# Graph attention with residual and layer norm on 8 cores: the first chunk of x in two loads, the transposed weights on ScalarE's queue, the sums of the weights behind the first projection

## The chip, the cores and the metric

The kernel runs on the 8 cores of one Trainium2 chip. Each core computes 1024 of the 8192 output rows by itself; the cores exchange nothing. The metric is the device time in microseconds (us) of the slowest core. Times inside a trace count from the first instruction of the core that is named.

## The reference, cut to what matters

x is 8192 x 128, adj is 8192 x 8192 (zeros and ones), the weight is 128 x 128 for 4 heads of 32 features.

```python
h_prime = (x @ weight.T).reshape(n, heads, f_out)
alpha_src = jnp.sum(h_prime * att_src, axis=-1)
alpha_dst = jnp.sum(h_prime * att_dst, axis=-1)
C = alpha_src[None, :, :] + alpha_dst[:, None, :]
tau = adj_t * jnp.exp(jnp.maximum(0.2 * C, C))
att_weights = tau / tau_sum
z = jnp.einsum('mnh,nhf->mhf', adj_t * att_weights, h_prime)
x = _layernorm(x + z.reshape(n, heads * f_out) + bias)
```

## The kernel before, in words

Because exp(max(0.2 C, C)) splits into a product of a source factor and a destination factor on either side of C = 0, a core needs, for each source node and each head, a mask of the destinations for which C is above zero (fp8, made by a comparison), and products of such masks with weighted features. The 8192 source nodes are 64 tiles of 128. For each tile ScalarE and VectorE make the masks of the 4 heads (L421 and L499), VectorE keeps the edges of adj in them (L523), and TensorE multiplies (L372 and L376). That is the long middle of the kernel. An epilogue on VectorE (L621 to L661) follows.

The change touches the head of the kernel. There SyncE issues in order: the weights as they are (`w_nat`, L230), the transposed weights into the first 128 columns of `w_ext` (L231), and then x transposed in 8 chunks of 1024 nodes, each 128 partitions x 4 KB, 512 KB (L233). ScalarE's queue issues the two attention vectors (L411, L412) and then loads its activation table. VectorE spreads the attention vectors over the heads (L477, L478); TensorE multiplies them with `w_nat` (L315) into `att_psum`; VectorE copies the result into the last 8 columns of `w_ext` (L481), into `w_s16` (L482) and, repeated, into `w_rep` (L486), and takes the absolute values of the weights (L484). TensorE sums those over the partitions with a matrix of ones (`w_sums`, L318), and VectorE makes `size_w` and `slack_w` out of the sums (L490, L491), which are used only much later, in `references` (L599, L601).

After that every engine follows an order written out by hand: `PE_ORDER`, `ACT_ORDER`, `DVE_ORDER` (L40 to L43), strings of steps with a chunk or head number. On TensorE "p" is the projection of a chunk with `w_ext` (L340, 8 products of two passes each), "d" a row of destination terms, made out of `w_rep` and chunk 0 (L352, two halves of two passes each), "s" the rough source terms (L327), "t" and "b" the turning and spreading of maxima (L357, L361). On ScalarE "p" copies a projected chunk out of PSUM (L434), "d" copies a destination row (L442), "c" makes masks. On VectorE "l" is the largest absolute value of a chunk of x (L576), "t0" the copy of the source terms of chunk 0 (L539, waits for ScalarE's copy of p0), "f" and "c" are comparisons (L499), "k" keeps edges, and "m0" is the first product of features and weights (L527), which ScalarE's first `high` (L428) and all that follows wait for. Each string is a strict order: a step that waits holds up all steps behind it on its engine.

SyncE issues the loads of adj behind those of x, each into the slot of the ring that its chunk of x had, as soon as that chunk is used up (L239 to L246).

Of the kernel before, what the change touches and what calls it, by code (L numbers as in the profile page):

```python
# [14 lines left out]
P = 128  # L15
# [9 lines left out]
CHUNK = 8  # L25
# [11 lines left out]

PE_ORDER = "p0 d0 d1 d2 d3 s0 s1 s2 s3 s4 p1 s5 s6 s7 p2 p3 t p4 b p5 p6 p7".split()  # L40
ACT_ORDER = "S p0 d0 d1 d2 d3 c0 p1 c1 p2 c2 p3 E e0 p4 p5 e1 h0 p6 h1 p7 q e2 h2 e3 S c3 h3".split()
DVE_ORDER = ("l0 l1 l2 t0 l3 f0 f1 l4 f2 f3 l5 l6 c0 l7 c1 c2 a f4 k0 k1 b t1 f5 g f6 t2 w0 r1 m0 m1 w1 r2 m2 x0 t3 r3 x1 x2 "
             "w2 c3 m3 w3 k2 k3 x3 f7").split()  # L43
ROW_HEADS = (3, 2, 1, 0)
EARLY_ROUNDS = 4
# [5 lines left out]
def gat_resnorm(nc, xT, x_own, adj, w_nat_in, w_t_in, att_src, att_dst, bias, out):  # L51
# [20 lines left out]
    with ExitStack() as ctx:  # L72
# [79 lines left out]
        max_all = ps[:, 6, P:P + HEADS + 1]  # L152

        w_in = sem("w_in")
        att_in = sem("att_in")
        x_in = [sem(f"x_in{c}") for c in range(NCH)]
        own_in = sem("own_in")
# [70 lines left out]
        @block.sync  # L228
        def _(sp):
            sp.dma_start(w_nat[:, :], w_nat_in).then_inc(w_in, 16)  # L230
            sp.dma_start(w_ext[:, 0:HF], w_t_in).then_inc(w_in, 16)  # L231
            for c in range(NCH):
                sp.dma_start(x_cols[:, c, :], xT[:, c * CHUNK * P:(c + 1) * CHUNK * P]).then_inc(x_in[c], 16)  # L233

            for r in range(NR):
                slot = r * ROUND % RING
                if r < RING // ROUND:

                    sp.wait_ge(proj_psum, (r + 1) * ROUND)  # L239
# [12 lines left out]
            for k in range(NPART):
                if k < NPART - 1:
                    sp.wait_ge(norm_by_scalar, k + 1)
                else:
                    sp.wait_ge(norm_by_vector, 1)
                sp.dma_start(out[k * PART * P:(k + 1) * PART * P, :].rearrange("(t p) k -> p t k", p=P),
                             y[:, part(k), :]).then_inc(stored, 16)
            sp.wait_ge(stored, 16 * NPART)
# [50 lines left out]

        @block.tensor
        def _(pe):
            pe.wait_ge(w_in, 32)
            pe.wait_ge(att_ready, 1)
            pe.matmul(att_psum, w_nat[:, :], att_cols[:, :], start=True, stop=True).then_inc(w_psum, 1)  # L315

            pe.wait_ge(w_ready, 3)
            pe.matmul(w_sums, ones[:, :], w_abs[:, :], start=True, stop=True).then_inc(w_psum, 1)  # L318

            def rough_terms(c):  # L320
                pe.wait_ge(x_in[c], 16)
                if c == 0:

                    pe.wait_ge(w_ready, 4)
                for t in range(CHUNK):
                    place = (c * CHUNK + t) * HEADS
                    mm = pe.matmul(rough[:, place:place + HEADS], x16[:, c, t * P:(t + 1) * P], w_s16[:, :],  # L327
                                   start=True, stop=True)
                mm.then_inc(rough_psum, 1)

            def project(c):
                pe.wait_ge(x_in[c], 16)
                if c == 1:

                    pe.wait_ge(d_copied, HEADS * NH)
                if c >= 2:
                    pe.wait_ge(hs_copied, c - 1)
                for t in range(CHUNK):
                    bank, place = 3 * (c % 2) + t // PER_BANK, t % PER_BANK * EXT
                    mm = pe.matmul(ps[:, bank, place:place + EXT], x_cols[:, c, t * P:(t + 1) * P], w_ext[:, :],  # L340
                                   start=True, stop=True)
                mm.then_inc(proj_psum, 1)

            def destination_rows(k):
                if k == 0:
# [15 lines left out]
                pe.matmul(max_all, ones[0:HEADS + 1, :], diag_max[:, :], start=True, stop=True).then_inc(max_psum, 1)  # L361

            for what in PE_ORDER:
                {"s": rough_terms, "p": project, "d": destination_rows, "t": turn_largest, "b": spread_largest}[what[0]](
                    int(what[1:] or 0))

            def products(jt, t):
# [41 lines left out]
        def _(act):  # L409
            with nc.allow_non_contiguous_dma(reason="two columns of 128 values"):  # L410
                act.dma_start(att[:, 0:1], att_src.rearrange("a h (f o) -> (a h f) o", o=1)).then_inc(att_in, 16)  # L411
                act.dma_start(att[:, 1:2], att_dst.rearrange("a h (f o) -> (a h f) o", o=1)).then_inc(att_in, 16)  # L412

            def compare(i):
                if i >= RING:
# [58 lines left out]
        def _(dve):  # L474
# [2 lines left out]
            dve.tensor_scalar(att_cols[:, 0:HEADS], head_mask[:, :], att[:, 0:1], STEEP, ALU.mult, ALU.mult)  # L477
            dve.tensor_scalar(att_cols[:, HEADS:8], head_mask[:, :], att[:, 1:2], STEEP, ALU.mult, ALU.mult).then_inc(att_ready, 1)  # L478
            dve.wait_ge(w_psum, 1)
            dve.wait_ge(w_in, 32)  # L480
            dve.tensor_copy(w_ext[:, HF:EXT], att_psum).then_inc(w_ready, 1)  # L481
            dve.tensor_copy(w_s16[:, :], att_psum[:, 0:HEADS]).then_inc(w_ready, 1)  # L482
            dve.wait_ge(w_ready, 1)
            dve.tensor_reduce(w_abs[:, :], w_ext[:, 0:HF + HEADS].rearrange("p (k o) -> p k o", o=1), AX.X, ALU.max,  # L484
                              apply_absolute_value=True).then_inc(w_ready, 1)
            dve.tensor_copy(w_rep[:, :, :], att_psum[:, HEADS:8].rearrange("p (h o) -> p h o", o=1)  # L486
                            .to_broadcast([P, HEADS, P])).then_inc(w_ready, 1)

            dve.wait_ge(w_psum, 2)
            dve.tensor_reduce(size_w[:, :], w_sums[:, 0:HF].rearrange("p (h f) -> p h f", h=HEADS), AX.X, ALU.max)  # L490
            dve.tensor_scalar(slack_w[:, :], w_sums[:, HF:HF + HEADS], CUT, None, ALU.mult).then_inc(w_ready, 1)  # L491

            rows_there = set()

# [114 lines left out]

            for what in DVE_ORDER:  # L610
                {"t": terms, "r": relative, "w": weights, "m": multiply, "x": low, "c": compare, "k": keep_edges,
                 "l": largest, "f": compare_last_head, "a": maxima, "b": maxima_of_all, "g": references}[what[0]](int(what[1:] or 0))

            EPI = 8

# [88 lines left out]
```

## Time and profile before

| what | us |
|---|---|
| runs (3) | 248.19, 248.72, 248.90; median 248.72 |
| profiled execution: its time | 248.41 |
| its spans, core 0 to 7 | 246.4, 245.8, 246.7, 244.8, 245.5, 246.2, 245.8, 244.8 |
| slowest core (2): TensorE, VectorE, ScalarE busy | 223.1 (90%), 228.9 (93%), 212.9 (86%) |
| granted clock, mean of the span, cores | 0.974 to 0.984 of 2.4 GHz |

The time of the execution is 1.71 us longer than the span of its slowest core. The three busy shares are averages over a head of some 40 us, a middle in which the three engines are all full, and a tail of some 20 us.

### The profile page before, as it was taken

To read this page: it belongs to the slowest core of one execution; us is meant where nothing else is said; L and a number is where in the kernel's file an instruction comes from. 1 tells how busy PE (TensorE), PEld (TensorE's weight loads), DVE (VectorE), ACT (ScalarE), POOL (GpSimd) and SP (SyncE) were. 2 spreads that over 40 slices of the span, in tenths; PEclk is the share of its full clock that TensorE was granted. 3 is DMA by queue.
4 is the path that set the end of the run, shared out by engine and by line. 5 is a ranking of instruction groups with operands and counts; after the bars stand their busy time and mean duration, and the time that the engine had idled before them with its cause. 6 is when DMAs were issued, how large, how long until landed. Compare 5 with 4: busy or idle time off the path is not lost.

```text
span 246.7 us, 11552 instructions; the slowest of 8 cores (244.8 to 246.7 us)
## 1 busy us (share of the span) xinstructions
PE 223.1 (90%) x5335; PEld 217.2 (88%) x5335; DVE 228.9 (93%) x314; ACT 212.9 (86%) x199; POOL 19.8 (8%) x39
## 2 busy tenths in 40 slices
PE   0799884999999999999999999999999999996950
PEld 0648784999999999999999999999999999995940
DVE  1679999999999999999999999999999999995893
ACT  2078999998999999999999999999999999995011
POOL 1000005920000000000000000000000000002341
PEclk9999998999999999999999999999999999999996
DMA  5994666465656565566656656565666655500011
GB/s 93 282 327 98 206 210 212 146 173 173 180 176 179 169 187 173 184 185 181 197 168 181 176 179 175 171 175 173 177 175 181 175 175 172 164 3 3 3 47 43
DMA packets 13265, 39.75 MB, mean 161 GB/s; under 512 B 1568, under 2 KB 4000, under 8 KB 13216
## 3 DMA queue, kind: packets, MB, share of 16 engines
q1 hardware_dynamic: 12928, 39.00, 53.6%
q8 instruction: 42, 0.69, 1.2%
q14 instruction: 7, 0.06, 0.1%
q10 hardware_dynamic: 288, 0.00, 0.1%
HBM read 38.47 MB, written 0.52 MB: 158 GB/s over the span
## 4 chain that ended last, share of the span: by engine, by line
ACT 73%; DVE 8%; issue 7%; PE 6%; DMA 3%; SPq 0%; POOLq 0%; ACTq 0%; POOL 0%; DVEq 0%
ACT masks L421 67%; ACT feat L428 4%; PE ps L352 3%; DMA adj_f<-in_xT 3%; PE ps L340 2%; ACT hs L434 2%; DVE val L527 1%; DVE stats L651 1%; DVE hs L625 1%; DVE hs L628 1%; DVE hs L638 1%; DVE hs L648 1%; PE ps L372 1%; DVE hs L621 1%; ACT L456 1%
## 5 line engine op out<-in xcount | busy, mean ns | idle before, releaser
L372 PE MATMUL ps<-feat,masks 128*128 128x66 f16 x4096 | 194.1, 194 | 5.6 <-DVE feat L534 3.5
L372 PEld LDWEIGHTS ps<-feat,masks 128*128 128x128 fp8e4 x4096 | 179.9, 98 | 6.2 <-issue 3.7
L421 ACT ACTIVATE masks<-d_rows,s_all 128x1024 fp8e4<-128x1024 f32 x133 | 177.7, 1460 | 0.1
L376 PE MATMUL ps<-feat,adj_f 128*128 128x132 f16 x1024 | 145.1, 223 | 0.0
L499 DVE TENSOR_SCALAR masks<-d_rows,s_all 128x1024 fp8e4<-128x1024 f32 x123 | 97.0, 835 | 0.4 <-ACT d_rows L442 0.4
L523 DVE TENSOR_TENSOR masks<-masks,adj_f 128x1024 f32<-128x1024 f32 x64 | 76.8, 1202 | 1.3 <-issue 1.3
L376 PEld LDWEIGHTS ps<-feat,adj_f 128*128 128x128 fp8e4 x1024 | 66.4, 98 | 0.0
L340 PE MATMUL ps<-w_ext,adj_f 128*128 128x136 f32 x128 | 18.2, 303 | 3.3 <-DMA adj_f<-in_xT 1.7
L340 PEld LDWEIGHTS ps<-w_ext,adj_f 128*128 128x128 f32 x128 | 17.0, 208 | 4.0 <-DMA adj_f<-in_xT 2.0
L527 DVE TENSOR_TENSOR val<-hs,wgt_n 128x1024 f32<-128x1024 f32 x16 | 19.4, 1219 | 0.0
L534 DVE TENSOR_TENSOR feat<-val,feat 128x1024 f16<-128x1024 f32 x16 | 19.4, 1218 | 0.0
L428 ACT ACTIVATE feat<-val 128x1024 f16<-128x1024 f32 x16 | 17.3, 1080 | 1.2 <-DVE val L527 1.2
L434 ACT ACTIVATE hs<-ps 128x408 f32<-128x408 f32 (+1 forms) x24 | 9.4, 474 | 9.7 <-PE ps L340 9.7
L296 POOL TENSOR_TENSOR xb<-xb,bias_rows 128x1024 f32<-128x1024 f32 x1 | 2.4, 2369 | 175.6 <-DVE masks L523 175.6
L470 ACT ACTIVATE hs<-hs,shift,rstd 128x128 f32<-128x128 f32 x6 | 2.6, 486 | 13.7 <-POOL shift L309 13.7
L576 DVE TENSOR_REDUCE x_max<-adj_f 128x1 f32<-128x1024 f32 x8 | 9.6, 1210 | 2.0 <-DMA adj_f<-in_xT 1.9
L352 PE MATMUL ps<-adj_f,w_rep 128*128 128x512 f32 x16 | 7.6, 630 | 0.0
L352 PEld LDWEIGHTS ps<-adj_f,w_rep 128*128 128x128 f32 x16 | 3.4, 217 | 3.6 <-issue 3.6
L442 ACT ACTIVATE d_rows<-ps 128x512 f32<-128x512 f32 x8 | 4.8, 597 | 2.0 <-PE ps L352 2.0
L282 POOL TENSOR_SCALAR w_rep<-wgt 128x64 f32<-128x64 f32 (+1 forms) x4 | 3.1, 800 | 37.3 <-ACT wgt L449 37.3
L456 ACT ACT_TABLE_LOAD x3 | 3.8, 1283 | 1.8 <-PEq L696 1.7
L315 PE MATMUL ps<-att_cols,w_nat 128*128 128x8 f32 x2 | 0.6, 358 | 5.0 <-DVE att_cols L478 5.0
(61 smaller groups left out, 46.6 us busy)
## 6 DMA issues: line engine op xcount, KB each, us to landing
adj_f<-in_adj SPq DMA_DIRECT2D x64, 512.0 KB, 3.7
adj_f<-in_xT SPq DMA_DIRECT2D x8, 512.0 KB, 10.5
xb<-in_x_own SPq DMA_DIRECT2D x1, 512.0 KB, 6.5
out_rows<-hs SPq DMA_DIRECT2D x4, 128.0 KB, 1.8
w_nat<-in_w_nat SPq DMA_DIRECT2D x1, 64.0 KB, 2.5
w_ext<-in_w_t SPq DMA_DIRECT2D x1, 64.0 KB, 3.0
bias_rows<-in_bias SPq DMA_DIRECT2D x1, 64.0 KB, 7.5
att<-in_att_src ACTq DMA_DIRECT2D x1, 0.5 KB, 2.7
```

Source lines behind the costliest of these rows:

```text
L340: mm = pe.matmul(ps[:, bank, place:place + EXT], x_cols[:, c, t * P:(t + 1) * P], w_ext[:, :], start=True, stop=True)
L352: pe.matmul(ps[:, 3 + n % 3, :], w_rep[:, ROW_HEADS[k], :], x_cols[:, 0, half * BANK:(half + 1) * BANK], start=True, stop=True).then_inc(d ...
L372: pe.matmul(ps[:, t, h * HALF:(h + 1) * HALF], m_f8[:, slot, nodes, h], feat[:, jt, h, level * HALF:(level + 1) * HALF], start=jt == 0 and ...
L376: mm = pe.matmul(ps[:, t, ALONE:SUMS], a_f8[:, slot, nodes, 3], by_level[:, jt, level, 1, :, :], start=False, stop=jt == NT - 1 and level ...
L421: op = act.activation(m_f8[:, i % RING, :, h], d_rows[:, h, :], ACT.Sigmoid, bias=s_all[:, i, h:h + 1], saturate=False)
L428: act.activation(columns(tiles, 0, kind), v, ACT.Copy).then_inc(high_done, 1)
L434: op = act.activation(hs[:, c * CHUNK + first:c * CHUNK + first + n, :], ps[:, 3 * (c % 2) + b, 0:n * EXT].rearrange("p (t k) -> p t k", t ...
L499: return dve.tensor_scalar(m_f8[:, i % RING, :, h], d_rows[:, h, :], s_all[:, i, h:h + 1], 0.0, ALU.add, ALU.is_gt, saturate=False)
L523: dve.tensor_tensor(masks[:, slots, :], masks[:, slots, :], adj_f[:, slots, :], ALU.min).then_inc(masks_ready, 1)
L527: dve.tensor_tensor(v, h_of[:, tiles, :, :], wgt_n[:, kind, tiles, :].rearrange("p t (h o) -> p t h o", o=1) .to_broadcast([P, PIECE, HEAD ...
L534: dve.tensor_tensor(columns(tiles, 1, kind), v, columns(tiles, 0, kind), ALU.subtract).then_inc(rest_done, 1)
L576: dve.tensor_reduce(x_max[:, c:c + 1], x_cols[:, c, :], AX.X, ALU.max, apply_absolute_value=True).then_inc(x_maxed, 1)
```

## The change

The second load of SyncE's queue, the transposed weights, goes to ScalarE's queue behind the attention vectors, with a semaphore of its own. Chunk 0 of x is loaded by two loads of 512 nodes each (128 partitions x 2 KB), the first with a semaphore of its own; the projection of chunk 0 waits for the first half, and for the second before its fifth product. The sums of the weights are a step "z" of TensorE, behind p0 and d0, and VectorE's two instructions on them are a step "z" behind l1 and ahead of l2. VectorE fills `w_rep` before it takes the absolute values of the weights, and the semaphore counts are changed to fit.

```diff
-PE_ORDER = "p0 d0 d1 d2 d3 s0 s1 s2 s3 s4 p1 s5 s6 s7 p2 p3 t p4 b p5 p6 p7".split()
+PE_ORDER = "p0 d0 z d1 d2 d3 s0 s1 s2 s3 s4 p1 s5 s6 s7 p2 p3 t p4 b p5 p6 p7".split()
-DVE_ORDER = ("l0 l1 l2 t0 l3 f0 f1 l4 f2 f3 l5 l6 c0 l7 c1 c2 a f4 k0 k1 b t1 f5 g f6 t2 w0 r1 m0 m1 w1 r2 m2 x0 t3 r3 x1 x2 "
+DVE_ORDER = ("l0 l1 z l2 t0 l3 f0 f1 l4 f2 f3 l5 l6 c0 l7 c1 c2 a f4 k0 k1 b t1 f5 g f6 t2 w0 r1 m0 m1 w1 r2 m2 x0 t3 r3 x1 x2 "
...
             sp.dma_start(w_nat[:, :], w_nat_in).then_inc(w_in, 16)
-            sp.dma_start(w_ext[:, 0:HF], w_t_in).then_inc(w_in, 16)
-            for c in range(NCH):
+            half = CHUNK * P // 2
+            sp.dma_start(x_cols[:, 0, 0:half], xT[:, 0:half]).then_inc(first_half_in, 16)
+            sp.dma_start(x_cols[:, 0, half:2 * half], xT[:, half:2 * half]).then_inc(x_in[0], 16)
+            for c in range(1, NCH):
...
-            pe.wait_ge(w_in, 32)
+            pe.wait_ge(w_in, 16)
             pe.wait_ge(att_ready, 1)
             pe.matmul(att_psum, w_nat[:, :], att_cols[:, :], start=True, stop=True).then_inc(w_psum, 1)
-            pe.wait_ge(w_ready, 3)
-            pe.matmul(w_sums, ones[:, :], w_abs[:, :], start=True, stop=True).then_inc(w_psum, 1)
+            pe.wait_ge(w_t_there, 16)
+            pe.wait_ge(w_ready, 1)
+            def sums_of_weights(_):
+                pe.wait_ge(w_ready, 4)
+                pe.matmul(w_sums, ones[:, :], w_abs[:, :], start=True, stop=True).then_inc(w_psum, 1)
...
             def project(c):
-                pe.wait_ge(x_in[c], 16)
+                if c == 0:
+                    pe.wait_ge(first_half_in, 16)
+                else:
+                    pe.wait_ge(x_in[c], 16)
...
+                    if c == 0 and t == CHUNK // 2:
+                        pe.wait_ge(x_in[c], 16)
...
+            act.dma_start(w_ext[:, 0:HF], w_t_in).then_inc(w_t_there, 16)
...
             dve.wait_ge(w_psum, 1)
-            dve.wait_ge(w_in, 32)
             dve.tensor_copy(w_ext[:, HF:EXT], att_psum).then_inc(w_ready, 1)
             dve.tensor_copy(w_s16[:, :], att_psum[:, 0:HEADS]).then_inc(w_ready, 1)
+            dve.tensor_copy(w_rep[:, :, :], att_psum[:, HEADS:8].rearrange("p (h o) -> p h o", o=1)
+                            .to_broadcast([P, HEADS, P])).then_inc(w_ready, 1)
+            dve.wait_ge(w_t_there, 16)
             dve.wait_ge(w_ready, 1)
             dve.tensor_reduce(w_abs[:, :], w_ext[:, 0:HF + HEADS].rearrange("p (k o) -> p k o", o=1), AX.X, ALU.max,
                               apply_absolute_value=True).then_inc(w_ready, 1)
...
+            def sizes(_):
+                dve.wait_ge(w_psum, 2)
+                dve.tensor_reduce(size_w[:, :], w_sums[:, 0:HF].rearrange("p (h f) -> p h f", h=HEADS), AX.X, ALU.max)
+                dve.tensor_scalar(slack_w[:, :], w_sums[:, HF:HF + HEADS], CUT, None, ALU.mult).then_inc(w_ready, 1)
...
             def largest(c):
+                if c == 0:
+                    dve.wait_ge(first_half_in, 16)
                 dve.wait_ge(x_in[c], 16)
```

## Rows read from the trace of the kernel before

**Rows 1.** Spans of the cores (four of the eight): core, us, mean granted TensorE clock.

```profile
core 1: 245.8 us, clock 0.974
core 2: 246.7 us, clock 0.984
core 3: 244.8 us, clock 0.975
core 5: 246.2 us, clock 0.977
```

**Rows 2.** Chain that ended last, core 2: start us, us, what.

```profile
1.70 6.91 DMA adj_f<-in_xT
8.65 3.99 PE ps L340 x16
12.65 7.41 PE ps L352 x16
...
225.21 1.24 DVE masks L523
```

**Rows 3.** Timeline of core 2, first 9 us: start us, us, engine, line [idle before].

```profile
1.23 0.42 SPq L231 DMA_DIRECT2D w_ext<-in_w_t  x1
1.23 0.46 ACTq L412 DMA_DIRECT2D att<-in_att_dst  x1
...
5.58 0.17 DVE L481 COPY w_ext<-ps 128x8 f32<-128x8 f32 x1 [0.75 <-PE ps L315]
...
8.65 3.99 PE L340 MATMUL ps<-w_ext,adj_f 128*128 128x136 f32 x16 [1.72 <-DMA adj_f<-in_xT]
```

**Rows 4.** Timeline of core 3, same columns.

```profile
6.18 0.81 PE L318 MATMUL ps<-w_abs,ones 128*128 128x132 f32 x2 [0.58 <-DVE w_abs L484]
...
6.78 3.82 PE L340 MATMUL ps<-w_ext,adj_f 128*128 128x136 f32 x16
...
7.30 1.21 DVE L576 TENSOR_REDUCE x_max<-adj_f 128x1 f32<-128x1024 f32 x1
...
13.18 1.22 DVE L576 TENSOR_REDUCE x_max<-adj_f 128x1 f32<-128x1024 f32 x1 [1.06 <-DMA adj_f<-in_xT]
...
14.31 1.52 DVE L499 TENSOR_SCALAR masks<-d_rows,s_all 128x1024 fp8e4<-128x1024 f32 x2
...
31.64 2.36 DVE L527 TENSOR_TENSOR val<-hs,wgt_n 128x1024 f32<-128x1024 f32 x2
```

**Rows 5.** VectorE's timeline of core 2, the same steps.

```profile
13.92 0.18 DVE L539 COPY s_all<-hs 128x32 f32<-128x32 f32 x1 [0.95 <-ACT hs L434]
...
15.63 1.52 DVE L499 TENSOR_SCALAR masks<-d_rows,s_all 128x1024 fp8e4<-128x1024 f32 x2 [0.41 <-ACT d_rows L442]
...
30.80 0.17 DVE L595 COPY glob<-ps 128x5 f32<-128x5 f32 x1 [0.35 <-PE ps L361]
...
33.45 1.22 DVE L527 TENSOR_TENSOR val<-hs,wgt_n 128x1024 f32<-128x1024 f32 x1
```

**Rows 6.** The end: TensorE's restart after its last wait, core 5, then core 3.

```profile
224.76 0.62 PE L372 MATMUL ps<-feat,masks 128*128 128x66 f16 x8 [1.96 <-DVE masks L523]
...
224.65 0.43 PE L372 MATMUL ps<-feat,masks 128*128 128x66 f16 x8 [1.38 <-DVE masks L523]
```

**Rows 7.** Windows: stretch, engines' busy us, granted clock, DMA share, GB/s; cores 5, 2, 3.

```profile
225.00:227.00 2.00, 2.00 (x35) 2.00 (x33) 0.00 (x0) 0.00 (x0) 2.00 (x1) 0.50 0.04 8
...
0.00:3.00 3.00, 0.00 (x0) 0.00 (x0) 0.00 (x0) 1.28 (x1) 1.23 (x11) 1.00 0.12 28
3.00:5.00 2.00, 0.03 (x1) 0.06 (x1) 0.36 (x2) 0.00 (x1) 0.00 (x0) 1.00 0.94 144
5.00:7.00 2.00, 1.35 (x4) 0.95 (x4) 1.12 (x5) 0.00 (x0) 0.00 (x0) 1.00 0.92 193
...
3.00:5.00 2.00, 0.00 (x0) 0.00 (x1) 0.36 (x2) 0.00 (x1) 0.00 (x0) 1.00 0.93 226
```

**Rows 8.** DMA issues by line: KB each, us from issue to landing.

```profile
w_ext<-in_w_t SPq DMA_DIRECT2D x1, 64.0 KB, 3.0
```

More of the change, by code:

```diff
@@ L154, in gat_resnorm @@
         w_in = sem("w_in")
+        w_t_there = sem("w_t_there")
+        first_half_in = sem("first_half_in")
         att_in = sem("att_in")
@@ L322, in rough_terms @@
                 if c == 0:
-                    pe.wait_ge(w_ready, 4)
+                    pe.wait_ge(w_ready, 3)
                 for t in range(CHUNK):
@@ L345, in destination_rows @@
                 if k == 0:
-                    pe.wait_ge(w_ready, 4)
+                    pe.wait_ge(w_ready, 3)
                 for half in range(NH):
@@ L363, in _ @@
             for what in PE_ORDER:
-                {"s": rough_terms, "p": project, "d": destination_rows, "t": turn_largest, "b": spread_largest}[what[0]](
+                {"s": rough_terms, "z": sums_of_weights, "p": project, "d": destination_rows, "t": turn_largest, "b": spread_largest}[what[0]](
                     int(what[1:] or 0))
@@ L485, in _ @@
                               apply_absolute_value=True).then_inc(w_ready, 1)
[L486 to L491, printed above, removed]
+            def sizes(_):
+                dve.wait_ge(w_psum, 2)
+                dve.tensor_reduce(size_w[:, :], w_sums[:, 0:HF].rearrange("p (h f) -> p h f", h=HEADS), AX.X, ALU.max)
+                dve.tensor_scalar(slack_w[:, :], w_sums[:, HF:HF + HEADS], CUT, None, ALU.mult).then_inc(w_ready, 1)
             rows_there = set()
@@ L611, in _ @@
                 {"t": terms, "r": relative, "w": weights, "m": multiply, "x": low, "c": compare, "k": keep_edges,
-                 "l": largest, "f": compare_last_head, "a": maxima, "b": maxima_of_all, "g": references}[what[0]](int(what[1:] or 0))
+                 "l": largest, "z": sizes, "f": compare_last_head, "a": maxima, "b": maxima_of_all, "g": references}[what[0]](int(what[1:] or 0))
             EPI = 8
```

## Prediction

> **What bounds the kernel now.** I read the spans of the cores first, because the metric is the slowest core. They differ by 1.9 us, and the profiled one, core 2, is the last [rows 1]. Then I read the chain that ended last on core 2 [rows 2]: it begins with the load of x, goes through the projection of chunk 0 (p0) and the destination rows (d0 to d3), and after the head is a long run of ScalarE's mask comparisons up to the last edges at 225.21. Then I read the timelines of the heads of core 2 and core 3 side by side, which the chain alone does not show [rows 3 to 5].
>
> The even cores are alike, and so are the odd ones. On core 2 TensorE stands idle from the sums of the weights until chunk 0 lands: p0 starts at 8.65 and ends at 12.64 [rows 3]. On core 3 chunk 0 is there by 6.8: p0 starts at 6.78, right behind the sums that started at 6.18, and ends at 10.60 [rows 4]. The windows say why: from 3 to 5 us core 2 moved 144 GB/s and core 3 226 GB/s at nearly the same DMA share [rows 7].
>
> From the first comparison f0 on, VectorE is what counts. On core 3 it runs without a gap from f0 at 14.31 to the first product m0 at 31.64, 17.33 us. On core 2 it takes 17.82 (15.63 to 33.45), of which 0.35 is a wait for TensorE in `references` [rows 4, 5]. Behind m0 all cores are rigid: span less m0 is 246.7 - 33.45 = 213.25 on core 2 and 244.8 - 31.64 = 213.16 on core 3 [rows 1, 4, 5]. So a microsecond at m0 is one at the end. What sets f0 differs: on core 3 chunk 3 landing at 13.18 (1.06 of idle time ahead of l3), on core 2 first ScalarE's copy of p0 (0.95 ahead of t0), then the copy of the destination row (0.41 ahead of f0) [rows 4, 5]. Only the even cores have something to gain from an earlier p0.
>
> There is one more thing at the end. Before its last stretch TensorE waits for VectorE's last edges. On core 5, after 1.96 us of waiting, the granted clock was 0.50 of full speed, which is the 1.2 GHz level, and eight products took 0.62 instead of 0.43; on core 3, after 1.38, it stayed at 2.4 GHz [rows 6, 7]. Core 5 has about the head of core 3 and ends 1.4 later [rows 1]. Core 1, with that head too, ends 1.0 later than core 3 [rows 1], by the same fall. Two of eight, both odd, both cores with the earlier head: today this is hidden below core 2.
>
> **The change, part by part.**
> 1. *Loads.* SyncE's queue has as many loads ahead of chunk 1 as before, so chunks 1 to 7 are issued when they were; the whole of chunk 0 is behind the same bytes. Its second half should land where chunk 0 lands now, 8.6 on core 2 and at most 6.8 on core 3. The first half is issued at 1.23, in the place of the transposed weights [rows 3]. On core 2, 3 x 28 + 2 x 144 = about 370 KB had moved by 5.0, and 64 + 256 + 64 KB are wanted, moved at 5.1. The whole chunk's 640 KB had moved at 5 + 270/193 = 6.4 [rows 7] and its landing was seen 2.2 later; the 64 KB load landed 3.0 after its issue, at 4.2 [rows 8], some 0.9 behind its bytes. Bounds for the first half are therefore 6.0 and 7.3; I take 6.5. On core 3, by the same steps, below 6.
> 2. *Transposed weights.* Issued by ScalarE at 1.23 + 0.46 = 1.69 instead of 1.23 [rows 3]. With the 3.0 of now they land at 4.7; at worst they land with chunk 0, at 8.6. I take below 6: they are 64 KB, and in their own queue only the two loads of 0.5 KB stand ahead of them. ScalarE's table load slips by 0.46 and is covered: ScalarE has nothing to do until p0 ends. Without that cover it would cost 0.46.
> 3. *p0.* The wait for the sums goes. `w_ext` is complete at 5.58 + 0.17 = 5.75 [rows 3], about 5.8 on core 3. On core 3 p0 starts at 5.85 instead of 6.78, 0.93 earlier, and ends at 9.7. On core 2 four of the eight products run from 6.5 to 8.5 (half of the 3.99), the rest from 8.6 to 10.6, or somewhat sooner if the clock is up by then. That is 2.0 earlier.
> 4. *d0 and z on TensorE.* d0 has four passes. The 7.41 for 16 [rows 2] are 0.43 each at full clock plus some slow ones at the start; d0 is 1.7 warm and up to 3.4 at 1.2 GHz. On core 3 the 3.82 of p0 show that the clock rose at its very end, near 10.3, so d0 from 9.5 (it follows p0's last pass by some 0.2 less) needs about 2.15, to 11.65. z is two passes like those of p0, 0.26 warm, and its result shows 0.2 later: 12.1 on core 3. On core 2, d0 from 10.4 with the clock rising near 10.5 ends near 12.1, z shows at 12.55; bounds 12.2 (clock up early) and 13.1 (up at 11.5). d1 to d3 are 0.26 behind for it, which the 0.9 or 2.0 won ahead of them covers.
> 5. *z on VectorE.* This is the part with a price. The two instructions on the sums took from 6.99 to 7.30, 0.31, in time that was idle [rows 4]. Now they stand ahead of l2, and l2, t0, l3 and f0 are queued behind a wait for TensorE's z. From z shown: 0.31, l2 1.13 (the step from l3 to f0, 13.18 to 14.31), t0 0.1, l3 1.13: f0 comes 2.67 behind. Core 3: 12.1 + 2.67 = 14.8 (14.5 to 15.0), against 14.31, so it **loses** about 0.45. Core 2: 12.55 + 2.67 = 15.2 (14.9 to 15.8), against 15.63, so it gains 0.4 there and not 2.0. With TensorE and ScalarE now 2 us ahead, the 0.35 in `references` and what goes with it should vanish: 17.33 to m0.
> 6. *`w_rep` ahead of the absolute values*: nothing on either path; d0 wants it only at 9.5.
>
> **The sum.** Core 3: m0 at 14.8 + 17.33 = 32.1, span 245.3. Core 2: m0 at 15.2 + 17.33 = 32.55, span 245.8 (245.4 to 246.3), against 246.7. If the clock falls at the end on one odd core, 245.3 + 1.0 or + 1.4 gives 246.3 to 246.7, and that core is then the slowest; on an even core it would be up to 247.1. I take 246.5 for the slowest. With the 1.71 around the span this makes 248.2. The profiled execution was 248.41, itself 0.31 below the median of 248.72. So I forecast **248.2, no change that can be told**. About 0.3% (0.75 us) is what a measurement of this kernel can tell from no change.
>
> **The rivals.**
> - *No clock falls at the end.* Then the even cores decide: 245.8 + 1.7 = **247.5**, faster by 0.5%. For it: six of eight cores had none, and the wait there differs by core. Against: two of eight had one (cores 1 and 5), and one is enough. Chance 0.33.
> - *The halves land together.* If a load's landing is mostly a fixed delay, the first half gains little over the whole. On core 2, with the whole chunk's 2.2 behind the bytes, it would land at 5.1 + 2.2 = 7.3: p0 from 7.3 to 11.3, d0 from 11.1 to 12.9 warm, z shown at 13.35, f0 16.0, m0 33.35, span 246.6, today's level: 248.3, or up to 249.7 if an even core's clock falls, of which I take **248.7**. For it: chunk 0 did land 2.2 behind its bytes. Against: the 64 KB load was only 0.9 behind. Chance 0.12. The Trainium skill (DMA: Bandwidth & Descriptors, the section on measured bandwidth and the anatomy of one DMA) speaks for this rival and against the change: a DMA costs about 2.0 us fixed plus its bytes over 436 GB/s, so loads are to be large. As an estimate by that page a half takes 2.6 and the whole 3.2, so with 0.47 between two issues the first half would land 1.07 ahead of 8.6, at 7.5, and the time would be this rival's; the trace does not agree on size, as the whole took 6.9 [rows 2].
> - *The transposed weights come late* (the slower side). They now share the DMA engines with both halves of chunk 0, which were issued at the same time or before. If they land with the second half, p0 cannot start: 8.6 to 12.6, d0 to 14.2 warm, z shown at 14.65, f0 17.3, m0 34.7, span 247.9, **249.6**, slower by 0.4%. It decides from a landing of 7.4 on, where core 2 has today's m0. For it: even cores move 144 GB/s there. Against: it is an eighth of the bytes, and took 3.0. Chance 0.10.
> - The forecast keeps 0.45. That the change does nothing is no case of its own: each part shows in the order of the instructions.
>
> **How the numbers follow.** Faster by over 0.3% is below 247.97: the first rival and a little of the forecast's lower side, 0.35. Slower by over 0.3% is above 249.47: most of the third rival, and an even core with fallen clock and a late z (32.95 + 213.2 + 1.4 + 1.7 = 249.3), 0.11. Within: 0.54. The range 247.2 to 249.2 holds the forecast nearly whole, most of the first and most of the second rival, about 0.8; it leaves out the third.
>
> **What would show it.** Right: p0 of core 2 starting near 6.5 and ending near 10.5; VectorE idle ahead of the sums' maxima by about 1.4 on core 3, released by TensorE's product with the ones; f0 on odd cores 0.2 to 0.7 later than 14.3, on even cores near 15.2; span less m0 still 213.2; the odd and even cores within 0.8 of each other, and the slowest one with a granted clock near 0.5 after 225. Wrong: f0 on core 3 at 14.3 or below (z costs nothing), on core 2 near 14.5 or at 16 and more, span less m0 other than 213.2 without a fallen clock, or p0 waiting for the transposed weights.

## The result, and the profile after

The changed kernel is **slower**: 252.34 us (median of the runs) against 248.8 for the kernel before on the same chip, a ratio of 1.0139 (95% interval 1.0118 to 1.016). The prediction was 248.2 us, no change that can be told, with a range from 247.2 to 249.2. The time lies outside the range, on the slow side. An execution can also fall into a slower state, in which half of the cores run at a lower clock (one of these six runs, 262.0): ratios compare the other runs, and a kernel for which no such comparison is on record is marked "no ratio" below and used for its trace alone.

The profiled execution took 252.37. The spans of its cores 0 to 7 are 248.2, 249.4, 248.7, 249.5, 250.6, 246.9, 250.3 and 246.2. First the view of the cores, of the slowest and of the fastest:

```profile
core 4: 250.6 us, clock 0.978
...
core 7: 246.2 us, clock 0.980
```

The cores now lie 4.4 us apart, where it was 1.9 [rows 1]. The chain that ended last on core 4, in the columns of [rows 2]:

```profile
1.23 7.22 DMA att<-in_att_dst
9.85 3.96 PE ps L356 x16
```

It begins with another load. What p0 waits for last on this core is no longer x but the destination attention vector, half a kilobyte, issued by ScalarE at 1.23. Its landing sets the small product with `w_nat`, that sets the last 8 columns of `w_ext`, and without them p0 can't begin. The DMA issues of the same core, KB each and us from issue to landing:

```profile
adj_f<-in_xT SPq DMA_DIRECT2D x2, 256.0 KB, 7.2
...
w_ext<-in_w_t ACTq DMA_DIRECT2D x1, 64.0 KB, 7.5
...
att<-in_att_src ACTq DMA_DIRECT2D x1, 0.5 KB, 3.2
att<-in_att_dst ACTq DMA_DIRECT2D x1, 0.5 KB, 7.2
```

The same lines for this core in the kernel before:

```profile
w_ext<-in_w_t SPq DMA_DIRECT2D x1, 64.0 KB, 3.0
att<-in_att_src ACTq DMA_DIRECT2D x1, 0.5 KB, 2.8
att<-in_att_dst ACTq DMA_DIRECT2D x1, 0.5 KB, 3.2
```

The source vector, issued 0.44 earlier, is hardly touched (3.2 against 2.8). The destination vector takes 7.2 instead of 3.2, the transposed weights 7.5 instead of 3.0: issued at 1.71, they land at 9.2, so that p0 could not have begun before 9.2 with the vector in time either. The timeline of core 4 shows who was issued beside whom, and then each step of the head:

```profile
1.22 0.42 SPq L236 DMA_DIRECT2D adj_f<-in_xT  x1
1.23 0.46 ACTq L428 DMA_DIRECT2D att<-in_att_dst  x1
...
1.71 0.45 ACTq L429 DMA_DIRECT2D w_ext<-in_w_t  x1
...
8.47 0.23 DVE L494 TENSOR_SCALAR att_cols<-head_mask,att 128x4 f32<-128x4 f32 x1 [8.47 <-DMA att<-in_att_dst]
...
9.59 0.17 DVE L497 COPY w_ext<-ps 128x8 f32<-128x8 f32 x1 [0.75 <-PE ps L321]
...
9.85 3.96 PE L356 MATMUL ps<-w_ext,adj_f 128*128 128x136 f32 x16 [0.30 <-issue]
...
16.02 0.29 DVE L508 TENSOR_REDUCE size_w<-ps 128x4 f32<-128x128 f32 x1 [3.15 <-PE ps L329]
...
18.63 0.81 DVE L517 TENSOR_SCALAR masks<-d_rows,s_all 128x1024 fp8e4<-128x1024 f32 x1
...
35.97 1.22 DVE L545 TENSOR_TENSOR val<-hs,wgt_n 128x1024 f32<-128x1024 f32 x1
```

Before, the load that SyncE issued at 1.23 was the 64 KB of weights [rows 3]; now it is 256 KB of x, at 1.22, and the vector issued beside it lands at 8.47. From there everything is a chain without slack: p0 at 9.85, VectorE idle for 3.15 until TensorE's sums show at 15.98, f0 at 18.63, m0 at 35.97.

On the other cores the vector took (cores 0 to 7) 4.3, 6.5, 6.0, 6.5, 7.2, 3.5, 6.8, 3.8; before, 3.1 to 3.3 on all eight. The weights took 5.5 to 8.0, and p0 starts between 7.21 and 9.85. m0 is at 33.14 to 36.10; before, it was at 31.54 to 33.45. On six of the eight cores, all but 2 and 4, it is the weights that p0 waits for last. So it is on core 7, where the vector is early:

```profile
5.00 0.23 DVE L494 TENSOR_SCALAR att_cols<-head_mask,att 128x4 f32<-128x4 f32 x1 [5.00 <-DMA att<-in_att_dst]
...
7.21 3.99 PE L356 MATMUL ps<-w_ext,adj_f 128*128 128x136 f32 x16 [1.13 <-DMA w_ext<-in_w_t]
```

And so it is on core 1, where the vector took 6.5 and the last columns of `w_ext` were complete at 9.04:

```profile
8.87 0.17 DVE L497 COPY w_ext<-ps 128x8 f32<-128x8 f32 x1 [0.75 <-PE ps L321]
...
9.70 3.99 PE L356 MATMUL ps<-w_ext,adj_f 128*128 128x136 f32 x16 [0.87 <-DMA w_ext<-in_w_t]
```

Core by core, the landings follow those of x. This is the time of landing of the first half of chunk 0 (issued at 1.22), of the vector (1.23), of the second half (1.69) and of the weights (1.70):

| core | first half | vector | second half | weights | p0 |
|---|---|---|---|---|---|
| 0 | 4.8 | 5.5 | 8.0 | 8.2 | 8.19 |
| 1 | 6.4 | 7.7 | 9.5 | 9.7 | 9.70 |
| 2 | 7.0 | 7.2 | 7.9 | 8.1 | 8.63 |
| 3 | 6.3 | 7.7 | 8.9 | 9.1 | 9.13 |
| 4 | 8.3 | 8.4 | 9.0 | 9.2 | 9.85 |
| 5 | 4.5 | 4.7 | 7.4 | 7.5 | 7.58 |
| 6 | 7.0 | 8.0 | 9.5 | 9.7 | 9.74 |
| 7 | 4.8 | 5.0 | 7.0 | 7.2 | 7.21 |

On every core each of ScalarE's two loads lands a little behind the half of x that SyncE issued beside it: the vector by 0.1 to 1.4, the weights by 0.1 to 0.2.

Last, TensorE's restart at the end of core 4 and the window around it, which answer to [rows 6, 7]:

```profile
229.11 0.61 PE L388 MATMUL ps<-feat,masks 128*128 128x66 f16 x8 [1.84 <-DVE masks L541]
```

```profile
229.00:231.00 2.00, 1.89 (x30) 1.89 (x31) 0.05 (x1) 0.00 (x0) 1.87 (x1) 0.54 0.03 8
```

The granted clock was 0.54 in that window, so mostly at the lower level, 1.2 GHz. It fell so on four cores, 0, 3, 4 and 6: their span less m0 is 214.3 to 214.6, and that of the other four 213.1 to 213.3.

### The profile page after: what moved, and what is told of

Same layout as the page of the kernel before. It is cut to its first block, busy times and chain, and to the rows that moved or that the text cites. A ratio compares the mean times of both kernels' runs of the same rounds, so it can differ in the third digit from the quotient of the medians.

```text
span 250.6 us, 11555 instructions; the slowest of 8 cores (246.2 to 250.6 us)
## 1 busy us (share of the span) xinstructions
PE 223.8 (89%) x5335; PEld 218.4 (87%) x5335; DVE 228.5 (91%) x314; ACT 212.9 (85%) x199; POOL 19.8 (8%) x39
## 4 chain that ended last, share of the span: by engine, by line
ACT 70%; DVE 13%; issue 8%; PE 4%; DMA 3%; ACTq 0%; POOLq 0%; POOL 0%; DVEq 0%
ACT masks L438 64%; ACT feat L445 4%; DMA att<-in_att_dst 3%; DVE masks L517 3%; DVE x_max L596 2%; PE ps L356 2%; DVE masks L541 1%; PE ps L388 1%; DVE val L545 1%; ACT hs L451 1%; DVE stats L671 1%; PE ps L368 1%; DVE hs L645 1%; DVE hs L648 1%; DVE hs L658 1%
## 5 line engine op out<-in xcount | busy, mean ns | idle before, releaser
L517 DVE TENSOR_SCALAR masks<-d_rows,s_all 128x1024 fp8e4<-128x1024 f32 x123 | 106.7, 983 | 0.0
L541 DVE TENSOR_TENSOR masks<-masks,adj_f 128x1024 f32<-128x1024 f32 x64 | 86.4, 1354 | 1.2 <-ACT masks L438 1.2
L552 DVE TENSOR_TENSOR feat<-val,feat 128x1024 f16<-128x1024 f32 x16 | 21.3, 1338 | 0.0
L545 DVE TENSOR_TENSOR val<-hs,wgt_n 128x1024 f32<-128x1024 f32 x16 | 21.2, 1333 | 0.0
```

The source lines that it names most:

```text
L517: return dve.tensor_scalar(m_f8[:, i % RING, :, h], d_rows[:, h, :], s_all[:, i, h:h + 1], 0.0, ALU.add, ALU.is_gt, saturate=False)
L541: dve.tensor_tensor(masks[:, slots, :], masks[:, slots, :], adj_f[:, slots, :], ALU.min).then_inc(masks_ready, 1)
L545: dve.tensor_tensor(v, h_of[:, tiles, :, :], wgt_n[:, kind, tiles, :].rearrange("p t (h o) -> p t h o", o=1) .to_broadcast([P, PIECE, HEAD ...
L552: dve.tensor_tensor(columns(tiles, 1, kind), v, columns(tiles, 0, kind), ALU.subtract).then_inc(rest_done, 1)
```

## The experiments

Two theories were to be told apart, and one part of the change to be priced. The diffs show the lines that matter; waits and semaphore counts that go with them are left out.

Theory 1: a small load of ScalarE's queue is late when a large load of x is issued by SyncE beside it or before it. In the changed kernel x has moved to 1.22, beside the destination vector. The rival, a queue theory: it is the third load in ScalarE's own queue, the weights, that holds the vector back. The part to be priced is the step "z".

**The two loads of chunk 0 alone** (kernel before, weights where they were, sums where they were):

```diff
...
             sp.dma_start(w_ext[:, 0:HF], w_t_in).then_inc(w_in, 16)
-            for c in range(NCH):
+            half = CHUNK * P // 2
+            sp.dma_start(x_cols[:, 0, 0:half], xT[:, 0:half]).then_inc(first_half_in, 16)
+            sp.dma_start(x_cols[:, 0, half:2 * half], xT[:, half:2 * half]).then_inc(x_in[0], 16)
+            for c in range(1, NCH):
```

> The kernel before with chunk 0 of x in two loads and nothing else: the transposed weights stay second in SyncE's queue, the sums stay ahead of p0. Theory 1 (the load of x that is issued beside the second attention vector, at 1.22 instead of 1.70, keeps the small loads of ScalarE's queue behind): att_dst lands 3.1 to 3.5 us after its issue, as in the kernel before, because the first x load is again issued at 1.70. Rival (the split itself, 2 KB rows in place of 4 KB, disturbs the small loads): att_dst takes 4 us or more here too. By theory 1 the even cores start p0 earlier than 8.4 and m0 falls to 32.0 to 32.8 there, the odd ones stay at 31.5 to 31.8: 247.3 to 248.6.

Measured: 0.9971 (0.9951 to 0.999). The vector took 3.0 to 3.6 on the eight cores, and p0 starts at 6.45 to 7.11 on all of them, right behind the sums of the weights. A repetition:

> The same kernel as e1_split_only once more, beside e8b on one chip: ratio 0.995 to 0.999.

Measured: 0.9961 (0.9942 to 0.998). The timeline of its core 2, with the loads and the head:

```profile
1.22 0.46 ACTq L422 DMA_DIRECT2D att<-in_att_dst  x1
1.23 0.42 SPq L232 DMA_DIRECT2D w_ext<-in_w_t  x1
1.70 0.42 SPq L235 DMA_DIRECT2D adj_f<-in_xT  x1
...
4.27 0.23 DVE L487 TENSOR_SCALAR att_cols<-head_mask,att 128x4 f32<-128x4 f32 x1 [4.27 <-DMA att<-in_att_dst]
...
6.53 3.83 PE L350 MATMUL ps<-w_ext,adj_f 128*128 128x136 f32 x16
...
14.25 1.52 DVE L509 TENSOR_SCALAR masks<-d_rows,s_all 128x1024 fp8e4<-128x1024 f32 x2
...
31.57 2.35 DVE L537 TENSOR_TENSOR val<-hs,wgt_n 128x1024 f32<-128x1024 f32 x2
```

With x 0.48 behind the vector, the vector lands at 4.27. The split does what it says: p0 no longer waits for x. This part of the change is a gain, small but beyond its interval, twice.

**The queue alone**: the weights in ScalarE's queue, chunk 0 whole and now issued at 1.22, the sums ahead of p0.

```diff
             sp.dma_start(w_nat[:, :], w_nat_in).then_inc(w_in, 16)
-            sp.dma_start(w_ext[:, 0:HF], w_t_in).then_inc(w_in, 16)
...
+            act.dma_start(w_ext[:, 0:HF], w_t_in).then_inc(w_t_there, 16)
```

> The kernel before with the transposed weights as third load of ScalarE's queue and nothing else: chunk 0 of x is one load, now issued at 1.22 by SyncE, the sums stay ahead of p0. Theory 1: att_dst takes 3.5 to 7 us to land and the weights 5.5 to 8, as in the changed kernel, although nothing is split; p0 starts 2 to 3 us later than before on the worst cores: 250 to 251.5. Rival (it is the split): att_dst lands in 3.5, the weights at about 5, and the time is 248.3 to 249.

Measured: 1.0147 (1.0115 to 1.0178). The vector took 6.1 to 9.0, the weights 8.9 to 10.0, p0 starts at 11.65 to 12.73, m0 is at 35.8 to 36.7. The weights, p0 and the time lie above what I had expected. This one part costs as much as the whole change. It does not yet say whether x beside the vector does it, or the weights behind it.

**x ahead of the weights, ScalarE's queue untouched**: the kernel before with two of SyncE's loads exchanged.

```diff
-            sp.dma_start(w_ext[:, 0:HF], w_t_in).then_inc(w_in, 16)
             for c in range(NCH):
+                if c == 1:
+                    sp.dma_start(w_ext[:, 0:HF], w_t_in).then_inc(w_in, 16)
```

> The kernel before with one exchange in SyncE's queue: the whole chunk 0 second and the transposed weights third. ScalarE's queue has its two loads as before and nothing is moved. Theory 1: att_dst takes 4 to 7 us although ScalarE's queue is untouched, the weights land with or behind chunk 0, ratio 1.008 to 1.018. Rival theory 2 (a third load in ScalarE's queue makes att_dst late): att_dst stays at 3.0 to 3.6 us.

Measured (no ratio; the profiled execution took 252.84): the vector took 8.4, 4.7, 8.0, 4.5, 6.0, 6.6, 8.8 and 4.6 on cores 0 to 7, the weights 4.3 to 9.3. The DMA issues of its core 6 and then its timeline:

```profile
w_ext<-in_w_t SPq DMA_DIRECT2D x1, 64.0 KB, 9.3
att<-in_att_src ACTq DMA_DIRECT2D x1, 0.5 KB, 3.1
att<-in_att_dst ACTq DMA_DIRECT2D x1, 0.5 KB, 8.8
```

```profile
1.23 0.46 ACTq L413 DMA_DIRECT2D att<-in_att_dst  x1
1.24 0.42 SPq L234 DMA_DIRECT2D adj_f<-in_xT  x1
...
10.04 0.23 DVE L478 TENSOR_SCALAR att_cols<-head_mask,att 128x4 f32<-128x4 f32 x1 [10.04 <-DMA att<-in_att_dst]
```

The queue theory falls here: ScalarE's queue holds the two vectors and nothing else, as before, and the second one took 5.7 more than the 3.1 of that core before all the same.

**The change with a spare load ahead of x**: 64 KB into a tile that nobody reads, so that x is issued at 1.70 again while the weights stay in ScalarE's queue.

```diff
             sp.dma_start(w_nat[:, :], w_nat_in).then_inc(w_in, 16)
+            sp.dma_start(spare[:, :], w_t_in).then_inc(stored, 16)
```

> The changed kernel with one more load of 64 KB (the transposed weights a second time, into a tile that nobody reads) in SyncE's queue ahead of chunk 0, so that x is again issued at 1.70 while ScalarE's queue stays as changed. Theory 1: att_dst is back at 3.1 to 3.6 us from its issue, the weights land at 5 to 7, and the time is near my forecast for the change, 248 to 249. Rival theory 2 (three loads in ScalarE's queue, or that queue as such, are late): att_dst still takes 4 to 7 us and the time stays at 251.3 to 252.6.

Measured: 1.0022 (0.9997 to 1.0047), with a load more. The vector took 3.1 to 3.7, though the weights are behind it in its queue; so theory 1 holds in this direction too. The weights, now the load issued beside x, took 4.4 to 6.2 instead of 3.0, 0.1 to 0.3 more than the first half of x on the same core, and p0 starts at 6.19 to 7.93. Of the DMA issues of its core 0:

```profile
w_ext<-in_w_t ACTq DMA_DIRECT2D x1, 64.0 KB, 6.2
...
att<-in_att_dst ACTq DMA_DIRECT2D x1, 0.5 KB, 3.7
```

**The change with the weights back on SyncE's queue**, ahead of x; all else as changed:

```diff
             sp.dma_start(w_nat[:, :], w_nat_in).then_inc(w_in, 16)
+            sp.dma_start(w_ext[:, 0:HF], w_t_in).then_inc(w_t_there, 16)
...
-            act.dma_start(w_ext[:, 0:HF], w_t_in).then_inc(w_t_there, 16)
```

> The changed kernel with the transposed weights back as second load of SyncE's queue: chunk 0 stays in two loads and the sums stay behind d0. Theory 1 (all of the late loads come from x being issued beside att_dst): att_dst 3.0 to 3.6 us, weights 2.8 to 3.5, p0 starts at 5.8 to 6.2 or with the first half, z shows at 12.0 to 13.0, f0 2.6 behind it, m0 at 32.0 to 33.0, ratio 0.996 to 1.002. Rival (split and moved sums add a delay of their own on top of the queue's): m0 at 34 or more and ratio above 1.006.

No ratio; in its trace the vector took 3.0 to 3.5. The kernel ran again:

> The same kernel as e5_weights_on_syncE once more, because its first timing was disturbed; the trace already showed att_dst at 3.0 to 3.5 and m0 at 31.7 to 33.5. From m0 plus 213.2 and up to 1.4 for a fallen clock: ratio 0.997 to 1.003. Rival: if something beside the head is slower in it, ratio above 1.006.

Measured: 1.0006 (0.9986 to 1.0026). The vector took 3.1 to 3.5, p0 starts at 5.87 to 7.12. The timeline of its core 6:

```profile
6.74 3.96 PE L357 MATMUL ps<-w_ext,adj_f 128*128 128x136 f32 x16 [1.19 <-DVE w_abs L503]
...
12.92 0.29 DVE L508 TENSOR_REDUCE size_w<-ps 128x4 f32<-128x128 f32 x1 [1.93 <-PE ps L330]
...
15.53 1.51 DVE L517 TENSOR_SCALAR masks<-d_rows,s_all 128x1024 fp8e4<-128x1024 f32 x2
...
32.84 2.35 DVE L545 TENSOR_TENSOR val<-hs,wgt_n 128x1024 f32<-128x1024 f32 x2
```

The line puts p0's wait down to `w_abs`, for which p0 does not wait in the code; the first half of x landed at 6.6. This is the head that the prediction had drawn, and its verdict, no change. The idle 1.93 ahead of `size_w` (0.72 to 1.93 on the eight cores) is where "z" shows. Its price is read from the times: this kernel and the two loads alone differ only in where the sums stand (and in the order of `w_rep`), ran on the same chip, and came out at 1.0006 and 0.9961, with intervals that do not meet. The step costs 0.45% there, some 1.1 us. In the two traces m0 is at 31.8 to 32.9 against 31.6 to 32.5, and the clock at the end fell on four cores (1, 4, 6, 7) against one, so only a part of the 1.1 is m0's own delay; how it divides, one trace of each can't say.

**The sums alone**: all loads as before, "z" as in the change.

```diff
-PE_ORDER = "p0 d0 d1 d2 d3 s0 s1 s2 s3 s4 p1 s5 s6 s7 p2 p3 t p4 b p5 p6 p7".split()
+PE_ORDER = "p0 d0 z d1 d2 d3 s0 s1 s2 s3 s4 p1 s5 s6 s7 p2 p3 t p4 b p5 p6 p7".split()
-DVE_ORDER = ("l0 l1 l2 t0 l3 f0 f1 ...
+DVE_ORDER = ("l0 l1 z l2 t0 l3 f0 f1 ...
```

> The changed kernel with all loads as before (the weights second in SyncE's queue, chunk 0 whole), so the sums alone are moved behind d0 and l1. Theory 3 (the sums stand in VectorE's road: from the end of TensorE's product with the ones, f0 is 2.67 behind): on even cores p0 starts at 8.6 as before, z shows at 14.5, f0 at 17.2, m0 at 34.5: 249.5 (249.0 to 250.1). On odd cores f0 at 14.8. Rival (the sums are hidden in idle time, all is due to late loads): f0 and m0 as before on every core, 248.2 to 248.9.

Measured: 1.0112 (1.007 to 1.0155). I had sized this too small: I had counted on a late p0 on the even cores alone, and here p0 of the odd cores starts at 8.40 to 8.58 too, where it was at 6.8 in the kernel before. Its core 5, in the timeline:

```profile
8.40 3.96 PE L348 MATMUL ps<-w_ext,adj_f 128*128 128x136 f32 x16 [2.81 <-DMA adj_f<-in_xT]
...
15.03 0.29 DVE L499 TENSOR_REDUCE size_w<-ps 128x4 f32<-128x128 f32 x1 [3.22 <-PE ps L326]
...
17.65 1.51 DVE L508 TENSOR_SCALAR masks<-d_rows,s_all 128x1024 fp8e4<-128x1024 f32 x2
```

With chunk 0 whole, p0 starts at 7.5 to 8.6 instead of 5.9 to 7.1, and "z", which stands behind p0 and d0, carries that delay straight to VectorE. So what the step costs hangs on how late p0 is: VectorE idles for 0.72 to 1.93 ahead of the sums' maxima with the early p0, and for 1.83 to 3.53 here. Within one kernel the wait does not follow p0's start strictly (1.01 on core 3 and 1.93 on core 6 of the kernel above, with p0 at 6.77 and 6.74).

**The change with the sums late**: "z" behind d3 on TensorE and behind c2 on VectorE.

```diff
-PE_ORDER = "p0 d0 z d1 d2 d3 s0 ...
+PE_ORDER = "p0 d0 d1 d2 d3 z s0 ...
-DVE_ORDER = ("l0 l1 z l2 t0 l3 f0 f1 l4 f2 f3 l5 l6 c0 l7 c1 c2 a f4 ...
+DVE_ORDER = ("l0 l1 l2 t0 l3 f0 f1 l4 f2 f3 l5 l6 c0 l7 c1 c2 z a f4 ...
```

> The changed kernel with its loads as they are, but TensorE's step z behind d3 and VectorE's step z behind c2, ahead of a. Theory 3 (the place of z on VectorE costs up to 2 us because l2, t0, l3 and f0 stand behind it): att_dst stays at 3.5 to 7.2, p0 starts as in the changed kernel, but from the end of p0 to f0 it takes 3.0 to 3.4 instead of 5.1, so m0 falls by 1.5 to 2: ratio 1.004 to 1.009. Rival (with loads this late z's place is hidden): ratio stays at 1.012 to 1.016.

Measured (no ratio), in the timeline of core 6:

```profile
9.47 4.00 PE L356 MATMUL ps<-w_ext,adj_f 128*128 128x136 f32 x16 [1.01 <-DMA w_ext<-in_w_t]
...
16.01 1.53 DVE L517 TENSOR_SCALAR masks<-d_rows,s_all 128x1024 fp8e4<-128x1024 f32 x2
...
33.82 2.35 DVE L545 TENSOR_TENSOR val<-hs,wgt_n 128x1024 f32<-128x1024 f32 x2
```

From the start of p0 to m0 it takes 33.82 - 9.47 = 24.35; on core 4 of the changed kernel it takes 35.97 - 9.85 = 26.12. Over cores 2 to 7 (cores 0 and 1 had a granted clock of 0.87 in this trace) it is 24.26 to 25.43 here and 25.93 to 26.93 there, in the mean 24.6 and 26.2. So where "z" stands behind l1, it costs about 1.6 on top of a late p0. The vector was as late as in the changed kernel (3.7 to 6.4).

**The two vectors exchanged** (the changed kernel, destination first), a single run:

```diff
-                act.dma_start(att[:, 0:1], att_src...
                 act.dma_start(att[:, 1:2], att_dst...
+                act.dma_start(att[:, 0:1], att_src...
```

> The changed kernel with the two attention vectors exchanged in ScalarE's queue. If the moment of issue decides, att_dst (now issued at 0.79) lands in 2.3 to 3.2 us on every core, and att_src (now at 1.22, beside x) in 3.5 to 7.2. If it is something about att_dst, it stays the late one.

Measured: one run of 252.27, against a median of 249.31 of the kernel before on that chip. Now the destination vector took 2.3 to 3.5, and the source vector, the one issued beside x, 5.2, 4.6, 7.2, 3.8, 5.1, 3.6, 5.4 and 3.7. The DMA issues of core 2:

```profile
att<-in_att_dst ACTq DMA_DIRECT2D x1, 0.5 KB, 3.2
att<-in_att_src ACTq DMA_DIRECT2D x1, 0.5 KB, 7.2
```

It is the place, not the tensor, that makes a load late.

**A first load of 64 KB and a second of 448 KB** for chunk 0 (the changed kernel otherwise):

```diff
-            sp.dma_start(x_cols[:, 0, 0:half], xT[:, 0:half]).then_inc(first_half_in, 16)
-            sp.dma_start(x_cols[:, 0, half:2 * half], xT[:, half:2 * half]).then_inc(x_in[0], 16)
+            sp.dma_start(x_cols[:, 0, 0:P], xT[:, 0:P]).then_inc(first_half_in, 16)
+            sp.dma_start(x_cols[:, 0, P:CHUNK * P], xT[:, P:CHUNK * P]).then_inc(x_in[0], 16)
```

> The changed kernel with chunk 0 cut into 64 KB and 448 KB instead of two halves; the wait of p0 for the rest is ahead of its second product. If the bytes of x that are issued by 1.7 decide, this is like the spacer of e4: att_dst lands in 3.1 to 3.7, and the weights (now beside 448 KB) in 4.4 to 6.2; ratio 1.000 to 1.006. If any load of x beside it will do, att_dst takes 3.5 to 7.2 and the ratio is 1.010 to 1.016.

Measured: 1.0124 (1.0063 to 1.0185), where I had expected 1.000 to 1.006 for an early vector. The vector took 3.3 to 4.2. But the time came back hardly at all, because the weights, issued at 1.72 beside the 448 KB, took 6.3 to 7.9, and p0 waited for them on all cores (8.07 to 9.68). The DMA issues of core 0, and its p0:

```profile
adj_f<-in_xT SPq DMA_DIRECT2D x1, 448.0 KB, 7.8
adj_f<-in_xT SPq DMA_DIRECT2D x1, 64.0 KB, 4.0
...
w_ext<-in_w_t ACTq DMA_DIRECT2D x1, 64.0 KB, 7.9
...
att<-in_att_dst ACTq DMA_DIRECT2D x1, 0.5 KB, 4.2
```

```profile
9.68 3.99 PE L355 MATMUL ps<-w_ext,adj_f 128*128 128x136 f32 x16 [3.19 <-DMA w_ext<-in_w_t]
```

Again each load of ScalarE's lands with the load of x beside it, 4.2 with 4.0 and 7.9 with 7.8. And this run separates the two late loads of the changed kernel: with the vector early and the weights as late as they were there (5.5 to 8.0), the ratio is 1.0124 against 1.0139, with intervals that overlap. As far as these ratios tell, the late weights are enough for nearly the whole loss.

**Towards a better version**: the two loads alone, with f0 ahead of l3 in VectorE's order.

> The kernel before with chunk 0 in two loads (as in e1_split_only) and VectorE's order l2 t0 f0 l3 f1 in place of l2 t0 l3 f0 f1, so that the wait for chunk 3 falls behind a comparison that needs only chunk 0. If VectorE's road from f0 on is what counts, m0 is 0.2 to 0.5 earlier than in e1 on the cores that waited for chunk 3: ratio 0.994 to 0.998. If the destination row is not yet copied when f0 comes, or chunk 3 is there anyway, nothing: as e1, 0.995 to 0.999.

No ratio; again:

> The same kernel as e8_split_f0_first once more. Its first trace had m0 at 31.4 to 32.3, against 31.5 to 32.3 in e1, so the exchange of f0 and l3 gives little: ratio 0.994 to 0.999, within 0.2% of e1b.

Measured: 0.9961 (0.9942 to 0.9979). And the same with the sums late, as in the experiment above, and the weights on SyncE's queue:

> The load order of before with chunk 0 in two loads, f0 ahead of l3, and the sums late on both engines: TensorE's z behind d3, VectorE's z behind c2. p0 no longer waits for the sums and starts at 5.8 to 6.4 instead of 6.5 to 7.1; VectorE pays 0.31 for z in its full road. By theory 3 the two nearly cancel: m0 31.2 to 32.3, ratio 0.993 to 0.999. If p0's start counted on the slowest core, 0.5 earlier than e8b: ratio below that of e8b by 0.002.

Measured: 0.9952 (0.9928 to 0.9976). Both beat the kernel before, neither can be told from the two loads alone (0.9961 and 0.9971), and neither trace has an earlier m0 (31.6 to 33.5 and 31.9 to 33.6, against 31.6 to 32.5). The gain that can be shown is that of the two loads.

## Why the prediction was wrong

**The step that failed** is the landing of the two small loads that complete `w_ext`: in part 2 "I take below 6" for the weights, and in part 3 "`w_ext` is complete at 5.58 + 0.17 = 5.75", which takes the landing of the attention vectors from the trace of before, although part 1 itself puts the first half of x "in the place of the transposed weights", at 1.23, beside the second vector. The runs showed that both land with the half of x issued beside them. The weights landed at 7.2 to 9.7, and p0 waited for them last on six of eight cores; of their bounds, 4.7 to 8.6, even the upper one was too low for four cores. The last columns of `w_ext` were complete at 9.76 on core 4, and p0 started there at 9.85 instead of 6.5: up to 9.2 the weights alone would have held it, and the vector added some 0.6.

**The third rival** had this mechanism, "if they land with the second half, p0 cannot start", and gave it 0.10: the weights landed 0.1 to 0.2 behind the second half on all eight cores. Its price was 249.6, worked out with a landing of 8.6. On core 4 p0 starts 1.25 later than that, and the clock fell at the end, 1.4: together 252.3. Of the signs of being wrong that the prediction named, p0 waiting for the transposed weights is the one that came. What no rival had is the late vector.

**Part 1, the loads.** Chunk 0 in two loads does gain where nothing is in its way: p0 at 6.45 to 7.15 on all cores with the two loads alone (forecast 6.5 on core 2). In the changed kernel the first half itself landed at 4.5 to 8.3, where the forecast had 6.5 for core 2, with bounds of 6.0 and 7.3, and below 6 for core 3; they came at 7.0 and 6.3. On core 4 the half came at 8.3, so there p0 would have been late by 1.8 from x alone.

**Parts 4 and 5** held once p0 is given its start. From the start of p0 to z shown the forecast of core 2 was 12.55 - 6.5 = 6.05; it is 6.13 on core 4, and 5.6 to 7.0 over the cores. From z shown to f0 the forecast was 2.67; on core 4 it is 15.98 to 18.63, 2.65. From f0 to m0 it was 17.33; there it is 17.34. With the weights back on SyncE's queue, z showed at 12.88 and f0 started at 15.53 on core 6 (forecast for the even cores 12.55 and 15.2), and the time was the forecast one, no change.

**Part 6**, `w_rep`, cost nothing that shows on core 4: 0.68 of VectorE's time behind `w_ext`, with d0 3.2 us behind its end.

**The end.** Span less m0 is 213.1 to 213.3 on the four cores without a fallen clock, forecast 213.2. Where it fell, 1.0 to 1.4 came on top, as forecast; but it fell on four cores, and core 4, the last, is one of them. Against core 2 of before: m0 is 35.97 - 33.45 = 2.5 later, and the fallen clock adds the rest, 1.4, together 3.9 of span.

**The sum by parts**, from the ratios: the two loads -0.3 to -0.4%, the sums behind p0 +0.45% with an early p0, the queue and with it x beside the vector another +1.3% (1.0006 to 1.0139, different chips). Each edit moved what the next one stood on, so they do not add when done alone: the queue alone cost 1.5%, the sums alone 1.1%.

**The price of a load in the second rival.** The 2.0 us plus the bytes over 436 GB/s that it takes from the Trainium skill stand there for loads that GpSimd issues (DMA: Bandwidth & Descriptors, the anatomy of one DMA), and these are issued by SyncE. No run here has such a load.

**What stays open** is how a load of x holds back 512 bytes of another queue. That the small load, 0.5 or 64 KB and of whichever tensor, lands just behind its large neighbour, is shown. The trace also keeps the signals of landing one by one, 16 for a load. On core 1 of the changed kernel each of the 16 signals of the weights, in order of time, comes 0.15 to 0.20 behind one of the second half of x (5.45 to 9.47 for x, 5.63 to 9.65 for the weights). On core 4 fifteen signals of the first half are there by 6.16 and the last at 8.29: a load waits for the slowest of its sixteen parts. The Trainium skill (DMA: Bandwidth & Descriptors, the section on queues, rings and completion order) says that a DMA engine takes turns between the queues that have work for it, packet by packet. By that alone the vector would wait for a packet or two that had been begun; the trace does not agree, as it waited up to 4 us more than before in the changed kernel, and 5.7 on one core with a whole chunk beside it. Nor is it only bytes in front: in the window from 5 to 7 us of the changed kernel, core 1, where the vector took 6.5, the DMA engines were less busy in the mean than on core 7, where it took 3.8. The last two columns are DMA share and GB/s; core 1, then core 7:

```profile
5.00:7.00 2.00, 0.00 (x0) 0.00 (x0) 0.00 (x0) 0.00 (x0) 0.00 (x0) 1.00 0.60 96
```

```profile
5.00:7.00 2.00, 0.57 (x2) 0.50 (x2) 1.19 (x5) 0.00 (x0) 0.00 (x0) 1.00 0.82 239
```

So on core 1 the DMA engines stood partly idle while the loads were due; the share is a mean over 16, and does not say which. Four of the five late cores (1, 3, 4, 6) are like it: a share of 0.60 to 0.68 from 5 to 7 us, and 5.97 to 7.32 us for SyncE to issue the seven other chunks, against 0.82 to 0.90 and 4.33 to 5.38 on the three early ones. A limit ahead of the engines, in the making of the transfers, would look like that; but core 2, with the vector at 6.0, has a share of 0.91 and issued in 4.17. So this is only argued and can't be the whole account, and no run takes that step apart.

## What to carry to other kernels

When a load is taken out of a queue, look at what moves up into its place and which small load of another queue is issued in the same moment; the landings in the trace of before hold only for that company. Forecast a small load that is issued together with a large one to land with the large one. In this kernel that means to keep the half-kilobyte and 64 KB loads that open a kernel at least one issue (0.47 us) ahead of the first large one, on all queues. And when work is moved "out of the way" behind a step, give its new place a price in terms of that step's lateness: here the same two small instructions stood in idle time before, and VectorE waited for them for 0.7 to 1.9 behind an early p0 and 1.8 to 3.5 behind a late one.

## What was not expected of the hardware

The landing of a 0.5 KB load goes with that of the load that another queue issues at the same time. Issued at 1.22 or 1.23 beside 64 KB of weights the vector took 3.1 to 3.3 in the kernel before and 2.9 to 4.2 over all runs with that order; beside 64 KB of x 3.3 to 4.2; beside 256 KB 3.5 to 7.2; beside 512 KB 4.5 to 8.8 and, with the weights in ScalarE's queue, 6.1 to 9.0. For the 64 KB of weights it is the same: 2.7 to 3.8 when issued 0.47 ahead of x, 4.4 to 6.2 beside its first half, 5.5 to 8.4 beside its second half, 0.47 behind the first. Where both were read, in the changed kernel and in three experiments (the spare load, the exchanged vectors, 64 and 448 KB), the small load landed 0.1 to 1.4 behind its neighbour.

Which cores are hit is not fixed: with x ahead of the weights the even cores were mostly the late ones (8.4, 8.0, 6.0, 8.8; but core 5 had 6.6), in the changed kernel cores 1 to 4 and 6. And the clock at the end isn't told by the length of the last wait alone: in the changed kernel core 5 restarted after 1.81 us at the 2.4 GHz level (eight products in 0.43), core 6 after 1.80 at the slower pace (0.57).
